# A token stage's norm, product and sum: two passes of two operations, and the last tile's second norm on VectorE

## The edit

The normalization, product and sum of three passes become two `scalar_tensor_tensor` passes: (hidden - mean) * g2, which doesn't need `rstd`, is placed before the wait for it, and * rstd + b2 after it. For the last tile, `xhat` is written by VectorE with `normed` and a semaphore of its own, in place of the negated mean on VectorE and the two activations on ScalarE; the waits that count `xhat_ready` are one lower from there on.

```diff
             for t in range(TILES):
 
-                sp.wait_ge(xhat_ready, 4 * TILES - 2 + t + 1)
+                sp.wait_ge(xhat_ready, 4 * TILES - 3 + t + 1)
...
             for t in range(TILES):
-                norm_tokens(t)
+                if t < TILES - 1:
+                    norm_tokens(t)
                 turn1(0, t)
...
                 r = stats(hid, t, EPS_TOK)
+                link(nc.vector.scalar_tensor_tensor(hid, hid, mv[:, t, 0:1], rows_b[0:TT, 1],
+                                                    ALU.subtract, ALU.mult))
                 between()
                 dve.wait_ge(rstd_ready, r)
-                link(normed(hid, hid, t))
-                link(nc.vector.tensor_tensor(hid, hid, rows_b[0:TT, 1], ALU.mult))
-                link(nc.vector.tensor_tensor(hid, hid, rows_b[0:TT, 2], ALU.add))
+                link(nc.vector.scalar_tensor_tensor(hid, hid, rstd[:, t:t + 1], rows_b[0:TT, 2],
+                                                    ALU.mult, ALU.add))
                 r = stats(hid, t, EPS_LN)
                 assert r == TILES + 2 * t + 2
+                if t == TILES - 1:
+                    dve.wait_ge(rstd_ready, r)
+                    normed(xhat[:, t, :], hid, t).then_inc(tok_last, 1)
+                    return
                 nc.vector.tensor_scalar(nmean[:, t:t + 1], mv[:, t, 0:1], -1.0, None,
                                         ALU.mult).then_inc(tok_mean, 1)
...
                 if n % 2 and t == TILES - 1:
                     pe.wait_ge(last_xhat, n // 2 + 1)
+                elif n == 0 and t == TILES - 1:
+                    pe.wait_ge(tok_last, 1)
                 else:
-                    pe.wait_ge(xhat_ready, n * TILES - n // 2 + t + 1)
+                    pe.wait_ge(xhat_ready, n * TILES - n // 2 - min(n, 1) + t + 1)
```

More of the change, by code:

```diff
@@ L269, in audio_tower @@
         last_xhat = sem("last_xhat")
-        tok_mean, tok_shift = sem("tok_mean"), sem("tok_shift")
+        tok_mean, tok_shift, tok_last = sem("tok_mean"), sem("tok_shift"), sem("tok_last")
         nmr_ready, hidden_ready = sem("nmr_ready"), sem("hidden_ready")
```

## The program it belongs to

```python
# x: 64 clips x 7 patches = 448 rows of 1024
x = layer_norm(x, g1, b1, 1e-6)
x = einsum('bpd,dh->bph', x, W) + b          # 448 x 512
h = layer_norm(x, g2, b2, 1e-6)              # (x - mean) * rsqrt(var + eps) * g2 + b2
h = h + attention(_layernorm(h, eps=1e-5))   # first attention block
...
```

## The kernel as it stood

| what | value |
|---|---|
| median of three runs | 631.39 us (628.47 to 632.03) |
| the profiled execution, its own time | 630.65 us |
| its span in the trace | 628.9 us |
| TensorE (PE) busy | 607.0 us, 97% of the span |
| VectorE (DVE) busy | 469.3 us, 75% |
| ScalarE (ACT) busy | 275.4 us, 44% |
| GpSimd (POOL) busy | 210.8 us, 34% |
| granted TensorE clock | 0.997 in the mean; 39 of the 40 slices of the span show 0.9 or more, one (about 267 to 283 us) 0.8 |

### Its profile

How to read it: one execution, slowest core, us unless ns; L and a number is a source line. 1 busy time by engine, 2 the same in 40 slices (tenths; PEclk the granted TensorE clock), 3 DMA queues, 4 the chain that set the end, 5 groups by cost and what they waited for, 6 DMA issues and landing times. The chain is left out here.

```text
span 628.9 us, 9668 instructions
## 1 busy us (share of the span) xinstructions
PE 607.0 (97%) x3111; PEld 443.6 (71%) x3111; DVE 469.3 (75%) x853; ACT 275.4 (44%) x461; POOL 210.8 (34%) x172
## 2 busy tenths in 40 slices
PE   7998999999999999999999999999999999989996
PEld 4456677777777777778888796666666766658884
DVE  4886987777787778476655647778778779889985
ACT  2245444445544445454444232333323333476783
POOL 2210355533345543327644330000000000026995
PEclk9999999999999999989999999999999999999999
DMA  8931666566665554000410002354334435000001
GB/s 249 355 111 55 254 234 238 193 217 219 235 258 220 196 218 160 2 0 1 132 45 0 0 2 76 98 149 122 110 106 139 122 93 152 19 1 1 1 2 59
DMA packets 26265, 76.13 MB, mean 121 GB/s; under 512 B 7056, under 2 KB 7184, under 8 KB 26240
## 3 DMA queue, kind: packets, MB, share of 16 engines
q1 hardware_dynamic: 26240, 75.82, 36.1%
HBM read 74.79 MB, written 1.02 MB: 121 GB/s over the span
## 5 line engine op out<-in xcount | busy, mean ns | idle before, releaser
L469 POOL TENSOR_TENSOR rstd<-mv,half 112x1 f32<-112x1 f32 x32 | 17.6, 550 | 238.6 <-DVE mv L843 227.3
L1310 PE MATMUL acc<-zT,woring 128*128 128x448 f32 x240 | 95.6, 541 | 0.0
L1345 PE MATMUL bank<-xT,wring 128*128 128x384 f32 (+1 forms) x304 | 90.8, 441 | 0.6 <-ACT xT L623 0.6
L489 POOL TENSOR_TENSOR regB<-regB 128x1536 bf16<-128x1536 bf16 (+1 forms) x18 | 49.8, 2768 | 123.8 <-DVE regB L956 123.8
L1345 PEld LDWEIGHTS bank<-xT,wring 128*128 128x128 f32 x304 | 53.0, 190 | 34.5 <-issue 7.8
L1310 PEld LDWEIGHTS acc<-zT,woring 128*128 128x128 f32 x240 | 43.3, 190 | 33.4 <-issue 33.4
L1357 PE MATMUL bank<-wring,xT 128*128 128x128 f32 x512 | 60.5, 276 | 0.0
L907 DVE TENSOR_TENSOR smM<-bank,causal 128x448 f32<-128x448 f32 x32 | 20.0, 624 | 53.9 <-PE bank L1425 53.1
L1357 PEld LDWEIGHTS bank<-wring,xT 128*128 128x128 f32 x512 | 58.7, 192 | 0.0
L490 POOL TENSOR_TENSOR regA<-regB 128x1536 bf16 (+2 forms) x18 | 50.9, 2827 | 2.8 <-POOL regB L489 2.2
L676 ACT ACTIVATE sm<-sm 128x28 f32<-128x28 f32 x32 | 7.2, 226 | 95.5 <-DVE sm L914 95.5
(11 more groups left out here) (193 smaller groups left out, 1260.7 us busy)
## 6 DMA issues: line engine op xcount, KB each, us to landing
wring<-wqkv SPq DMA_DIRECT2D x16, 768.0 KB, 5.3
regB<-wf SPq DMA_DIRECT2D x16, 768.0 KB, 6.7
wg<-wg SPq DMA_DIRECT2D x16, 768.0 KB, 8.0
regB<-words SPq DMA_DIRECT2D x128, 66.0 KB, 2.2
woring<-wo SPq DMA_DIRECT2D x32, 256.0 KB, 2.7
wring<-wq SPq DMA_DIRECT2D x16, 384.0 KB, 3.3
krT<-scales SPq DMA_DIRECT2D x16, 192.0 KB, 3.3
regB<-scales SPq DMA_DIRECT2D x16, 192.0 KB, 3.2
```

The lines of the kernel that those rows point to most:

```text
L489: link(nc.gpsimd.tensor_tensor(qr[:, cc], absw[s][:, cc], qd[:, cc], ALU.add))
L1310: last = mm(acc[o][:, 0:NT], woring[s][:, o * P:(o + 1) * P], zT[:], start=False, stop=at(j, HEADS - 2))
L1345: last = mm(packed(bq, tiles), w[:, k * P:(k + 1) * P], later((spread, dense)[n](xT[:, k, :], tiles)), start=(k == 0), stop=(k == KD - 1))
```

## Timing with the edit

The kernel needs nearly the same time, 0.43% less.

After the change the kernel took 627.56 us (median of 19 runs, 626.43 to 630.42) against 630.55 us for the kernel before in the same comparison (19 runs, 628.47 to 632.73). The ratio is 0.9957, with a 95% interval from 0.9944 to 0.997: 2.7 us faster by the ratio (1.9 to 3.5 us), 3.0 us between the medians. The profiled spans are 628.9 us before and 625.8 us after.

What follows compares the result with a forecast made beforehand. The prediction took TensorE's 1.86 us wait for the last tile to set the token stage's end. The tile comes 2.9 us earlier, TensorE's queries limit the gain to 1.9 us, roughly 1 us becomes slack: 629.4 us, range 627.0 to 631.5.

Steps and rivals of the forecast that it cites:

- The prediction's mechanism: Token stage, last tile: TensorE stands 1.86 us until ScalarE's normalized tile arrives; time won there should reach the end.
- The last tile's bias add: Last tile on VectorE: starts near 40.7 instead of 41.62 us, after matmuls ending at 40.59 us; 0.9 us won.
- From that add to the pass behind the root: Last tile on VectorE: stays 2.5 us, because the new first pass fits the 0.67 us wait for the root.
- One pass of 0.66 us: Last tile after the root: one two-operation pass of about 0.66 us stands where 2.0 us stood.
- about 1 us of slack: Last tile ready near 46.2 us, 2.9 us earlier; TensorE can't use all, so roughly 1 us becomes slack.
- TensorE's queries would hold the transposes: Last tile on TensorE: queries hold it until 47.2 us; transposes move from 49.15 to about 47.2, gaining 1.9 us.
- What is won there would reach the end: After the last tile's gap TensorE is nearly always busy, so time won there should reach the kernel's end.
- The way to end slower: Shifted schedule meets two more lowered-clock slices, 2.5 us each, giving 634.5 us; chance of over 0.5% slower 0.04.

## Looking back

### Why the prediction was right, and where its steps were off

The prediction's mechanism held: in the token stage TensorE, the busiest engine, waited for the last tile, and the change ends that wait. The main cause of the gain is that wait, 1.86 us in the profile before and gone after. The number that shows it: with the last tile's norm repeated four more times on VectorE, so that TensorE waits 1.83 us again and the rest of the change stays, the kernel took 629.63 us against 629.70 us for the kernel before (ratio 1.0009, 0.9996 to 1.0023), while the kernel as changed took 627.70 us beside it (ratio 0.9969, 0.995 to 0.9989). Among the runs of these three kernels with a mean granted clock of 0.997 or less, the wait put back costs 1.8 us (630.22 against 628.40 us in the mean, 629.63 against 627.88 in the median).

Point by point:

- The last tile's bias add would start right behind the last matmuls, 0.9 us sooner. It did: VectorE now waits 0.60 us for these matmuls, which end at 41.26 us, and starts at 41.30 us. Counted from the first tile's transposes, that is 0.20 us instead of 1.19 us, so 0.99 us sooner.
- From that add to the pass behind the root would stay 2.5 us, with the new first pass hidden in the wait for the root. This step failed by its size: it took 44.30 - 41.30 = 3.00 us. The pass does run while GpSimd computes the root, but the root then took 0.99 us instead of 0.55 us. Where VectorE had no such pass beside it, in the same tile at 46.26 us, the root took 0.55 us again.
- One pass of 0.66 us would stand where 2.0 us of passes stood. Its length was 0.75 us, and the next step began 45.09 - 44.30 = 0.79 us after it. The price had been taken from a pass that reads PSUM in another stage.
- The tile would be ready well before TensorE could take it, with about 1 us of slack. With these two terms mis-sized, 0.4 us remained in the trace, and a run in which the last norm was done twice (0.58 us more) moved the transposes by 0.23 us: a slack of 0.35 us.
- TensorE's queries would hold the transposes, so that about 1.9 us are won. The limit was right: the transposes follow the queries without a gap, and the mis-sized terms went into the slack. From the first tile's transposes to the last one's the stage went from 8.72 to 6.70 us, 2.02 us. But the gain isn't one number: in another execution of the kernel before the same stretch took 8.27 us, so that 1.6 us are won there. What differs is a norm on VectorE beside three GpSimd memsets, 1.86 or 1.39 us, which the old chain carried to the end and the new one absorbs.
- Both parts of the change count, and they don't add. The two passes alone brought the stage to 7.00 us, the moved norm alone to 7.61 us. In both of these profiles VectorE's norm beside the memsets took 1.39 us, as in the execution of the kernel before whose stage took 8.27 us. Against that one they won 1.27 and 0.66 us, 1.93 us of parts for 1.57 us together (8.27 to 6.70 us), as TensorE's order takes the rest.
- What is won there would reach the end: the first head's scores and the end of the first attention, over 200 us later, both stand 1.41 us earlier after the change, which is the 2.02 us less a start that was 0.67 us later, within 0.1 us.
- The way to end slower was that the shifted schedule would meet two more stretches of lowered clock, at 2.5 us each. It didn't come: no profile shows more than one such stretch, it cost 1.6 us, and it came in both profiles of the kernel before and in one of the two of the kernel after.

The predicted time, 629.4 us, was the median of three runs less 2 us. The measured 627.56 us lies 1.8 us lower, for two reasons. The three runs' median (631.39 us) was above that of 19 (630.55 us). And the first comparison gave 3.0 us between medians, the second, beside other runs of the kernel before, 2.0 us; their intervals (1.9 to 3.5 us and 0.7 to 3.1 us, from the ratios) overlap from 1.9 to 3.1 us. In the first pair of profiles 1.6 us of the difference is a lowered clock in the kernel before, at 271 to 279 us, that also came in the second profile of the kernel after. The clock moves single runs by over 1 us: of the 19 runs of the kernel after in the first comparison, the 9 at a mean clock of 0.999 or more took 627.06 us in the median, the 8 at 0.997 or less 628.35 us. The clocks of the 19 runs of the kernel before beside them are not on record, so it isn't shown that the whole excess over 2 us is such chance. With the wait put back, all the rest of the change brought nothing measurable over all runs, and 0.5 us (means) to 1.2 us (medians) at like clock, within the scatter: a second cause of up to about 1 us stays open.

### What to carry to other kernels

Read the wait that the change removes, and then what stands next in the order of the engine that waited: here TensorE's own queries capped the gain at 2.0 us of a chain that had become 2.4 us shorter (8.72 to 6.70 us, and 0.35 us of slack). A product or sum that doesn't need the late statistic can be drawn in front of the wait for it, but only what that wait lasts is free, and the work beside it can make the wait longer (here the root took 0.99 us instead of 0.55 us). For a gain of a third of a per cent count the stretch in the trace, put the wait back alone to test the cause, and compare runs at like granted clock; the times of single parts didn't tell 1.3 from 0.7 us.

### What the runs showed of the hardware

VectorE and GpSimd held each other up. GpSimd's root of a single column took 0.55 us alone and 0.99 us with a `scalar_tensor_tensor` of VectorE beside it; in the kernel after, VectorE's pass runs from 43.05 to 43.79 us and the root from 43.21 to 44.20 us, so the root ends 0.41 us behind the pass. Beside VectorE's bias add, which takes one input from PSUM, the root took 0.55 us too (41.73 us in the kernel before, the add from 41.62 to 42.30 us). VectorE's norm of a 112 x 1024 tile took 0.80 us alone and 1.39 or 1.86 us beside three GpSimd memsets: in the first case the third memset took 1.06 us, in the second 0.52 us. The Trainium skill, "SBUF — State Buffer", section "SBUF: two separate sides", calls the port pair that these engines share "an **exclusive lock**, not a bandwidth split", held for a whole instruction. This trace agrees: the norm ends 0.55 us behind the second memset in the first case (23.82 against 23.27 us) and 0.55 us behind the third in the second (24.05 against 23.50 us), and the third memset of the first case ends 0.45 us behind the norm. Two executions of the same program, the kernel before, took the two orders, which differ by 0.47 us of VectorE's time; of the eight profiles three show 1.39 us and five 1.86 us.

The start of a stage fed by DMA moved by 3 us between executions: the first transposes came between 39.15 us (the two passes alone) and 42.11 us (the moved norm alone), and the third tile's rows, for which VectorE waits, between 14.87 and 17.93 us in the same two profiles. Such a spread hides the gain in any single pair of runs.

TensorE's granted clock fell once, near 270 to 280 us, in five of the eight profiles, in both kernels; in the first pair this cost 1.6 us. In windows of 1 us it read 0.50, that is 1.2 GHz in place of 2.4 GHz, for some 3 to 4 us. The kernel before (stretch, its length, busy us of TensorE, granted clock):

```profile
272.00:273.00 1.00, 0.57 (x4) 1.00 0.00 0
273.00:274.00 1.00, 0.98 (x7) 0.88 0.00 0
274.00:275.00 1.00, 1.00 (x7) 0.50 0.00 0
275.00:276.00 1.00, 1.00 (x7) 0.50 0.00 0
276.00:277.00 1.00, 1.00 (x6) 0.50 0.00 0
277.00:278.00 1.00, 1.00 (x11) 0.92 0.00 0
```

Ahead of it, from about 270 to 273 us, TensorE did little but transposes and was busy 0.57 to 0.63 of each microsecond. The run of the two passes alone has such a stretch too (0.55 to 0.65 from 267 to 270 us), and there the clock stayed at 1.00.
